# Feed-forward matmuls of a decoder layer: fp32 operands in two float32r parts in place of three bf16 parts

### What is the reference?

```python
# x: (4, 512, 256), w_gate and w_up: (768, 256), w_down: (256, 768), int32
scale = 1.0 / 127.0
gate = x @ (w_gate * scale).T
up = x @ (w_up * scale).T
h = silu(gate) * up
y = layernorm(x + h @ (w_down * scale).T)
```

### Which lines change?

The three bf16 parts of x and h become two parts of type float32r: the high part is the value rounded to that type by the write, and the low part is the rest, value minus high part. The weights are written as float32r too. The parts of h no longer have a place for each block but a ring of three slots that all batches share. The middle part's cast and the subtraction behind it are gone for x and for h.

```diff
-        wg = as_bf16(late["wg"])
-        wd = ffn[0].bitcast(BF16)[:, 0:MF * D].rearrange("p (k n) -> p k n", k=MF)
+        ffn_w = [rounded("w_gate", KT * HID, v_win_at + 4 * FFN_INT), rounded("w_up", KT * HID, v_win_at + 4 * (FFN_INT + KT * HID)),
+                 rounded("w_down", KT * HID, qkv_at)]
+        wg, wu = (w.rearrange("p (k n) -> p k n", k=KT) for w in ffn_w[0:2])
+        wd = ffn_w[2].rearrange("p (k n) -> p k n", k=MF)
...
+        SLOTS = 3
+        h_hi, h_lo = (rounded(n, SLOTS * L, arena_at + 4 * (19816 + i * SLOTS * L)).rearrange("p (s c) -> p s c", s=SLOTS)
+                      for i, n in enumerate(("h_hi", "h_lo")))
...
                     for w, o, done in ((wg, gate_bank(n), "gate_mm"), (wu, up_bank(n), "up_mm")):
                         if n >= 4:
                             pe.wait_ge(s5["h_out"].sem, n - 1)
-                        for j, part in enumerate(("x_lo", "x_mid", "x_hi")):
+                        for j, part in enumerate(("x_lo", "x_hi")):
                             for k in range(KT):
-                                i = mm(o[:], w[:, k, m * P:(m + 1) * P], parts[b % 2][part][:, k, :],
-                                       start=(j == 0 and k == 0), stop=(j == 2 and k == KT - 1))
+                                i = mm(o[:], w[:, k, m * P:(m + 1) * P], A5[b % 2][part][:, k, :],
+                                       start=(j == 0 and k == 0), stop=(j == 1 and k == KT - 1))
...
                     for t in range(TT):
-                        for j, part in enumerate(("h_lo", "h_mid", "h_hi")):
-                            i = mm(bank[6 + t // 2][:, (t % 2) * D:(t % 2 + 1) * D], parts[b % 2][part][:, m, t * P:(t + 1) * P],
-                                   wd[:, m, :], start=(m == 0 and j == 0 and t % 2 == 0), stop=(m == MF - 1 and j == 2),
+                        for j, part in enumerate((h_lo, h_hi)):
+                            i = mm(bank[6 + t // 2][:, (t % 2) * D:(t % 2 + 1) * D], part[:, n % SLOTS, t * P:(t + 1) * P],
+                                   wd[:, m, :], start=(m == 0 and j == 0 and t % 2 == 0), stop=(m == MF - 1 and j == 1),
                                    skip_group_check=True)
...
                     act.wait_ge(s5["h_out"].sem, n + 1)
-                    nc.scalar.copy(parts[u]["h_hi"][:, m, :], A5[u]["h"][:, m % 2, :]).then_inc(s5["h_split"].sem, 1)
-                    act.wait_ge(s5["h_rest"].sem, n + 1)
-                    nc.scalar.copy(parts[u]["h_mid"][:, m, :], A5[u]["h"][:, m % 2, :]).then_inc(s5["h_split"].sem, 1)
+                    nc.scalar.copy(h_hi[:, n % SLOTS, :], A5[u]["h"][:, m % 2, :]).then_inc(s5["h_hi_out"].sem, 1)
...
-                def hidden_rest(b, m, n):
-                    u = b % 2
-                    dve.wait_ge(s5["h_split"].sem, 2 * n + 1)
-                    v.tensor_tensor(A5[u]["h"][:, m % 2, :], A5[u]["h"][:, m % 2, :], parts[u]["h_hi"][:, m, :],
-                                    ALU.subtract).then_inc(s5["h_rest"].sem, 1)
-
                 def hidden_low(b, m, n):
-                    u = b % 2
-                    dve.wait_ge(s5["h_split"].sem, 2 * n + 2)
-                    v.tensor_tensor(parts[u]["h_lo"][:, m, :], A5[u]["h"][:, m % 2, :], parts[u]["h_mid"][:, m, :],
+                    dve.wait_ge(s5["h_hi_out"].sem, n + 1)
+                    v.tensor_tensor(h_lo[:, n % SLOTS, :], A5[b % 2]["h"][:, m % 2, :], h_hi[:, n % SLOTS, :],
                                     ALU.subtract).then_inc(s5["h_lo_out"].sem, 1)
```

More of the change, by code:

```diff
@@ L19 @@
 I32 = mybir.dt.int32
-BF16 = mybir.dt.bfloat16
+F32R = mybir.dt.float32r
 ALU = mybir.AluOpType
@@ L182, in layer, with next_at, rounded @@
         bank = [banks[:, i, :] for i in range(8)]
+        def next_at():
+            return (nc.sbuf_base + 31) // 32 * 32
+        def rounded(name, width, at):
+            return nc.alloc_sbuf_tensor_at(name, [P, width], F32R, offset=at)[:, :]
+        v_win_at = next_at()
         v_win = sb("v_win", [P, 2, BT, D])
@@ L187, in layer @@
         delta = sb("delta", [P, BT, D])
+        arena_at = next_at()
         arena = sb("arena", [P, 30624])
@@ L197, in layer @@
             "not_dc": (2, XH), "is_dc": (2, XH), "dc_row": (1, P),
-            "ffn_int": (2, KT * HID), "wg": (KT * HID // 2,)})
+            "ffn_int": (2, KT * HID)})
+        FFN_INT = 2 * 4 * P + 4 * HALF + KT * D + KT * 2 * D + KT * D + 2 * 2 * XH + P
         dft, idft, xq_w, xkv_w, xo_w = (late[n] for n in ("dft", "idft", "xq_w", "xkv_w", "xo_w"))
         not_dc, is_dc, dc_row = (late[n] for n in ("not_dc", "is_dc", "dc_row"))
+        qkv_at = next_at()
         qkv_w = sb("qkv_w", [P, KT, 3 * D])
         ffn = [late["ffn_int"][:, 0, :], late["ffn_int"][:, 1, :], qkv_w[:, :, :].rearrange("p k n -> p (k n)")]
-        as_bf16 = lambda w: w.bitcast(BF16)[:, 0:KT * HID].rearrange("p (k n) -> p k n", k=KT)
-        wg = as_bf16(late["wg"])
-        wd = ffn[0].bitcast(BF16)[:, 0:MF * D].rearrange("p (k n) -> p k n", k=MF)
+        ffn_w = [rounded("w_gate", KT * HID, v_win_at + 4 * FFN_INT), rounded("w_up", KT * HID, v_win_at + 4 * (FFN_INT + KT * HID)),
+                 rounded("w_down", KT * HID, qkv_at)]
+        wg, wu = (w.rearrange("p (k n) -> p k n", k=KT) for w in ffn_w[0:2])
+        wd = ffn_w[2].rearrange("p (k n) -> p k n", k=MF)
         stats = sb("stats", [P, BT, NG, 3, H])
@@ L222, in layer @@
         g1x_w = carve(arena, {"g1x_w": (KT, GH)}, at=B * NJ * D)["g1x_w"]
-        wu = as_bf16(arena[:, 29600:30624])
         g1s_w = sb("g1s_w", [P, GH])
@@ L1631, in layer @@
         A5 = []
-        for at, sg_at, h_at, split_at, xr_at, y_at, ln_at in ((2048, 4608, 9216, 19816, 10240, 0, 5632),
-                                                             (6144, 11264, 12288, 13312, 17920, 24424, 25448)):
-            a5 = carve(arena, {"x2T": (KT, L), "x_hi": (KT, L // 2), "x_mid": (KT, L // 2), "x_lo": (KT, L // 2)}, at=at)
+        for u, (at, sg_at, h_at, xr_at, y_at, ln_at) in enumerate(((2048, 4608, 9216, 10240, 0, 5632),
+                                                                  (6144, 11264, 12288, 17920, 24424, 25448))):
+            a5 = {}
+            for i, n in enumerate(("x_hi", "x_lo")):
+                a5[n] = rounded(f"{n}{u}", KT * L, arena_at + 4 * (at + i * KT * L)).rearrange("p (k c) -> p k c", k=KT)
             a5.update(carve(arena, {"sg": (2, L)}, at=sg_at))
             a5.update(carve(arena, {"h": (2, L)}, at=h_at))
-            a5.update(carve(arena, {"h_hi": (MF, L // 2), "h_mid": (MF, L // 2), "h_lo": (MF, L // 2)}, at=split_at))
             a5.update(carve(arena, {"xr": (TT, D)}, at=xr_at))
@@ L1641, in layer @@
             A5.append(a5)
[L1642 to L1645, removed]
+        SLOTS = 3
+        h_hi, h_lo = (rounded(n, SLOTS * L, arena_at + 4 * (19816 + i * SLOTS * L)).rearrange("p (s c) -> p s c", s=SLOTS)
+                      for i, n in enumerate(("h_hi", "h_lo")))
+        s5 = signals(5, {"x_turned5": 2, "hi_out": 2, "lo_out": 2, "gate_mm": 6, "up_mm": 6,
+                         "gate_silu": 6, "h_out": 6, "h_hi_out": 6, "h_lo_out": 6,
                          "y5_mm": 1, "res5": 2, "ln_st": 9, "ln_rs": 1, "y_out": 4, "stored_even": 16, "stored_odd": 16}, ())
@@ L1887, in turn @@
                     else:
-                        pe.wait_ge(s5["rest_out"].sem, s5["rest_out"].at(b, 0))
+                        pe.wait_ge(s5["lo_out"].sem, s5["lo_out"].at(b, 0))
                     for k in range(KT):
@@ L1899, in gates @@
                     elif n == 1:
-                        pe.wait_ge(s5["rest_out"].sem, s5["rest_out"].at(0, 2))
+                        pe.wait_ge(s5["lo_out"].sem, s5["lo_out"].at(0, 2))
                     elif n == 2:
@@ L1905, in gates, with down @@
                             pe.wait_ge(s5["h_out"].sem, n - 1)
-                        for j, part in enumerate(("x_lo", "x_mid", "x_hi")):
+                        for j, part in enumerate(("x_lo", "x_hi")):
                             for k in range(KT):
-                                i = mm(o[:], w[:, k, m * P:(m + 1) * P], parts[b % 2][part][:, k, :],
-                                       start=(j == 0 and k == 0), stop=(j == 2 and k == KT - 1))
+                                i = mm(o[:], w[:, k, m * P:(m + 1) * P], A5[b % 2][part][:, k, :],
+                                       start=(j == 0 and k == 0), stop=(j == 1 and k == KT - 1))
                         i.then_inc(s5[done].sem, 1)
-                def down(b, m):
+                def down(b, m, n):
                     if m == 0 and b:
@@ L1998, in _ @@
                     if n >= 2:
-                        down(*steps[n - 2])
-                down(*steps[-2])
-                down(*steps[-1])
+                        down(*steps[n - 2], n - 2)
+                for n in (len(steps) - 2, len(steps) - 1):
+                    down(*steps[n], n)
             @block.scalar
@@ L2102, in ffn_weights, with x2_high @@
```

(27 more changed lines are left out.)

### What does the profiler show before the change?

One profiled execution on the slowest core, in us unless ns is written; L12 is line 12 of the kernel. 1 busy time (PEld: TensorE's weight loads), 2 busy tenths in 40 slices (PEclk: granted clock), 3 DMA queues, 4 the chain that ended last, 5 costly groups with the idle time before them and its releaser, 6 DMA issues.

```text
span 663.7 us, 16965 instructions
## 1 busy us (share of the span) xinstructions
PE 570.7 (86%) x7446; PEld 409.4 (62%) x7446; DVE 464.9 (70%) x898; ACT 281.7 (42%) x510; POOL 118.1 (18%) x102
## 2 busy tenths in 40 slices
PE   4886889898998999887998867799999799879983
PEld 1454567676767667765544445688888665446542
DVE  1986857867786787854859999364266875676674
ACT  1766545433452344332365542333322545444541
POOL 1001520250061016000011223353000000000000
PEclk9898979999999999987999888799999899989998
DMA  6600710330051014120421117100000000000001
GB/s 182 222 3 2 232 55 4 122 105 4 8 178 44 4 34 129 35 99 34 172 84 32 33 32 243 32 1 0 1 1 1 1 0 1 1 32 1 33 21 44
DMA packets 26536, 37.50 MB, mean 57 GB/s; under 512 B 4641, under 2 KB 13602, under 8 KB 26463
## 3 DMA queue, kind: packets, MB, share of 16 engines
q1 hardware_dynamic: 26463, 36.42, 17.1%
HBM read 34.31 MB, written 2.10 MB: 55 GB/s over the span
## 4 chain that ended last, share of the span: by engine, by line
PE 20%; DVE 17%; ACT 6%; issue 6%; POOL 1%; POOLq 0%; DVEq 0%
PE bank L1805 6%; PE bank L1787 3%; PE bank L1862 2%; DVE arena L2502 2%; DVE arena L2509 2%; PE bank L1876 2%; ACT arena L2192 2%; ACT arena L2194 1%; DVE arena L2279 1%; PE bank L1908 1%; DVE arena L149 1%; ACT short L2098 1%; DVE arena L2318 1%; PE bank L1808 1%; PE bank L690 1%
## 5 line engine op out<-in xcount | busy, mean ns | idle before, releaser
L298 DVE SCALAR_TENSOR_TENSOR arena<-bank,conv_w,arena 128x511 f32<-128x511 f32 (+2 forms) x72 | 53.1, 746 | 17.3 <-ACT arena L457 14.0
L1523 POOL COPY arena<-v_win 128x256 f32<-128x256 f32 x32 | 20.2, 660 | 171.7 <-PE bank L775 171.7
L2055 ACT COPY arena<-bank 128x512 f32<-128x512 f32 x40 | 23.3, 584 | 56.0 <-PE bank L1805 37.1
L1805 PE MATMUL bank<-v_win,arena 128*128 128x256 f32 x192 | 46.0, 389 | 0.0
L1920 PE MATMUL bank<-v_win,arena 128*128 128x256 bf16 x288 | 36.1, 277 | 8.3 <-DVE arena L2522 7.3
L1190 ACT COPY arena<-bank 128x512 f32<-128x512 f32 x40 | 21.7, 589 | 48.2 <-PE bank L901 48.2
L1805 PEld LDWEIGHTS bank<-v_win,arena 128*128 128x128 f32 x192 | 37.3, 196 | 5.6 <-issue 0.4
L1787 PE MATMUL bank<-v_win,arena 128*128 128x256 f32 x128 | 33.5, 425 | 7.7 <-DVE arena L2348 4.4
L775 PE MATMUL bank<-arena 128*32 128x128 f32 x512 | 35.7, 409 | 4.9 <-ACT arena L1140 3.1
L1908 PE MATMUL bank<-arena,v_win 128*128 128x512 bf16 x144 | 35.9, 386 | 3.8 <-DVE arena L2502 1.7
L1920 PEld LDWEIGHTS bank<-v_win,arena 128*128 128x128 bf16 x288 | 28.1, 99 | 17.1 <-DVE arena L2522 8.2
(11 more groups left out here) (284 smaller groups left out, 1345.0 us busy)
## 6 DMA issues: line engine op xcount, KB each, us to landing
arena<-in_toep_w SPq DMA_DIRECT2D x32, 256.0 KB, 3.0
arena<-in_toep_l SPq DMA_DIRECT2D x32, 256.0 KB, 3.9
arena<-in_xT SPq DMA_DIRECT2D x12, 512.0 KB, 4.7
arena<-in_x SPq DMA_DIRECT2D x4, 512.0 KB, 4.0
arena<-in_ctx SPq DMA_DIRECT2D x4, 512.0 KB, 4.2
out<-arena SPq DMA_DIRECT2D x4, 512.0 KB, 2.9
qkv_w<-in_qkv_wT SPq DMA_DIRECT2D x1, 768.0 KB, 5.4
v_win<-in_w_gateT SPq DMA_DIRECT2D x1, 768.0 KB, 4.7
```

The source lines that it names most:

```text
L298: return nc.vector.scalar_tensor_tensor(out=acc[:, j:L], in0=src[:, 0:L - j], scalar=conv_w[:, m, CONV_K - 1 - j:CONV_K - j], in1=acc[:, j:L],
L1805: i = mm(oo, src[:, k, f * P:(f + 1) * P], w[:, k, :], start=(k == 0), stop=(k == KT - 1 and f > 0))
L2055: nc.scalar.copy(dst(i), bank[RING_FIRST + n % RING].rearrange("p (t c) -> p t c", c=dst(i).shape[-1]))\
```

### How long did it take before?

| | before |
|---|---|
| time, median of 3 runs | 660.46 us (660.17 to 665.36) |
| span of the profiled execution | 663.7 us |
| TensorE (PE) busy | 570.7 us, 86% |
| weight loads (PEld) busy | 409.4 us, 62% |
| VectorE (DVE) busy | 464.9 us, 70% |
| ScalarE (ACT) busy | 281.7 us, 42% |
| mean granted TensorE clock | 0.956 of full speed |
| feed-forward matmuls, gate and up (L1908), busy | 35.9 + 35.0 us, 288 instructions |
| feed-forward matmuls, down (L1920), busy | 36.1 us, 288 instructions |

### Did it help?

Run time went down by 5.5%.

| | before | after |
|---|---|---|
| time, median of 4 runs each | 661.4 us (660.2 to 665.4) | 628.3 us (623.2 to 631.0) |
| ratio, with its 95% interval | | 0.9453 (0.9402 to 0.9505) |
| span of the profiled execution | 663.7 us | 626.1 us |
| time of that execution | | 627.85 us |
| PE / PEld / DVE / ACT busy | 570.7 / 409.4 / 464.9 / 281.7 us | 540.1 / 409.9 / 444.3 / 263.7 us |

By this ratio the kernel became 5.5% faster; the two medians of the table are 33 us or 5.0% apart. A second measurement, with the kernel before 13 times and the kernel after 4 times on one chip, gave 665.8 and 624.3 us, ratio 0.9371 (0.9329 to 0.9413).

The account below looks back on a forecast made before the run. TensorE was taken to bound the feed-forward; 22 us from three batches, 5 from the first, 1.3 each from the earlier start and the tail sum to 30 us saved, giving 631 us, range 620 to 652.

Parts of the forecast that it names:

- the reason given first: Feed-forward: TensorE sets the pace, 3.9 us a steady step, 12 gate and up plus 12 down matmuls.
- a chain of 3.3 us a step: Feed-forward, beside TensorE: hidden product, cast, rest, cast, low part take 3.3 us; the change removes 1.31 us.
- Its 26.6 us for a batch of the kernel before: Feed-forward batch before: steps of 3.9 us, the turn and TensorE's wait for the residual, 26.6 us together.
- The next limit: Feed-forward after: chain of 2.0 us a step plus VectorE's once-a-batch work in its queue; about 19 us a batch.
- The earlier start: Before the first gate matmul: shorter splitting gives 1.3 us.
- the first batch: First feed-forward batch, among fp32 work: gives 5 of its 7.8 us.
- The other three batches: Three feed-forward batches after the first: 7.5 us gained for each, 22 us.
- the tail: End of the kernel: a shorter tail gives 1.3 us.
- The float32r rate: TensorE's feed-forward matmuls: float32r columns cost the bf16 rate, so a step falls to 2.6 us.
- The strongest counter-case: TensorE: float32r streams like one of two fp32 records; step 5.4 us, kernel about 695 us; slower overall 0.10.
- The milder counter-case: Down matmuls: 256 columns no longer hide weight loads of 196 to 217 ns; down 1.6 us, kernel about 640.

### Why the prediction came out right in the time and wrong in the mechanism

**The forecast was 631 us (620 to 652), and 628.3 was measured.** The forecast gain of 30 us stands against 33 between the medians, 37.6 in the profiled pair (one execution of each kernel) and 41 in the second measurement, of both kernels on one chip. The size was near the first of these and over 11 us short of the last; the reason given first was wrong, so that the nearness is in part luck.

**What set the pace before: missed.** The prediction said that TensorE sets the pace of the feed-forward, with a chain of 3.3 us a step beside it. Over a batch it is the other way round. The chain of VectorE and ScalarE (product, cast, rest, cast, low part), with the residual, the layer norm and the splitting of the next x in the same queues, took 26.66 us a batch, from one residual addition to the next; TensorE needed 24.3 and made up the rest by waiting for the residual. Over two full batches VectorE and ScalarE waited only for each other, and TensorE's waits for the residual were the sign that it was ahead. Between them, TensorE ran steps of 3.90 us without a gap, as the values it needed were there, and that stretch was read as the pace of the whole. With a third of the matmuls taken out and the chain kept, the pace stayed at 26.66 us and the kernel took 662.9 us where before took 665.8, 0.6% less. With the chain shortened and all matmuls kept it took 647.6. The step that failed compared step with step, 3.9 against 3.3, and left out VectorE's work that comes once a batch, which it counted only for the kernel after. Its 26.6 us for a batch of the kernel before hits 26.66, but supports nothing: TensorE's work plus TensorE's wait fills the distance whichever engine sets it.

**The main cause.** The shorter chain of VectorE and ScalarE freed the pace, and the fewer matmuls then used what it had freed; the gain needs both. The chain lost a cast and a subtraction a block, 6 times 1.31 us, and one of each for both halves of the next x, 1.28 and 1.22 us. By the lengths of these instructions that is 10.4 of the 10.7 us between 26.66 and the 15.93 that the short chain takes with half of the matmuls left out. That freed the pace down to TensorE's own 24.27 us, 2.4 us a batch. The fewer matmuls, worth almost nothing before, then took it on from 24.27 to 17.55, 6.7 us a batch. Measured on one chip, of the whole time: fewer matmuls alone 3 us, shorter chain alone 18, both 41 (44 with bf16 in place of float32r, which is less exact).

**The next limit: too high.** The prediction counted 19 us a batch afterwards, against 26.6 before, because VectorE's queue would come close behind. The pace is 17.55, set by TensorE (busy for all of it in one batch), and with half of its matmuls left out the chain takes 15.93. The two full distances gave 18.2 us, 9.1 each against the 7.5 counted.

**The terms of the sum.** Cut at the first gate matmul of each batch, the profiled pair shows which was too small. The earlier start gave 1.1 us (1.3 counted) and the first batch 6.3 (5 counted). The other three batches gave 30.3, where 22 and 1.3 for the tail were counted. It is the side of before that was low there: up to its last down matmul they took 87.6 us, not three times 26.6, and 57.3 afterwards, three times 19. The second batch alone took 32.0 us before: in it TensorE waited 1.7 us for VectorE's products and 3.7 for the residual.

**The float32r rate: nearly right.** The prediction took the bf16 rate, 2.6 us a step; it measured 2.77, against 2.60 with bf16. That is 24 times 0.17 us, about 4 us of TensorE's work; 2.8 of them were seen in the time. The Trainium skill ("FP8 and Floating Point Precision", TensorE Precision Notes) reads reduced-precision fp32 as 4 bytes truncated to 22 bits, against four passes for true fp32; the trace agrees in that a float32r matmul of 256 columns is one record of 0.115 us, where a true fp32 one is two records of 0.216 each (sixteen of them take 3.62 us, the last of which lasts 0.38). The strongest counter-case, a rate like one of those two records and 695 us, is thereby out.

**The weight load: larger, but hidden.** The milder counter-case was a load that 256 columns no longer cover. The loads did become nearly as long as feared, 188 ns against 196 to 217. Yet matmuls of 256 columns follow each other in 0.115 us, since the loads overlap: in the trace they are 188 ns long and start 0.12 us apart.

### What carries over to other kernels?

Measure the pace of a stage from one occurrence to the next of something that happens once a round and always at the same place of a queue, and hold each engine's own work in that round against it. Then ask which engines wait for which in that round: here VectorE and ScalarE never waited for TensorE. The engine with the largest busy share need not be the limit if two others hand a value back and forth: 24.3 us of TensorE stood against a chain of 26.66, and a third fewer matmuls brought 0.6%. When two limits lie close together, price a change by what it does to both; removing one alone shows only the distance to the other.

### What did the hardware show beyond that?

Float32r is 7% slower than bf16 on TensorE, in the same proportion at 512 columns (0.232 against 0.216 us) and at 256 (0.115 against 0.108). What causes it was not isolated. Its weight loads are twice as long. The groups of loads for the down matmuls, first of the kernel after, then of the one with two bf16 parts (busy us, mean ns):

```profile
L1933 PEld LDWEIGHTS bank<-w_down,h_hi 128*128 128x128 f32 x96 | 18.0, 188 | 0.8
```

```profile
L1933 PEld LDWEIGHTS bank<-w_down,h_hi 128*128 128x128 bf16 x96 | 9.4, 98 | 3.0
```

The Trainium skill ("TensorE: Matmul & The Clock Gate", Weight-path perf modes — Fast Weight Load (FWL) and DoubleRow) says that the fast weight load reads weights 32 bits at a time, two bf16 values, with no gain for fp32. The 188 against 98 ns agree with it if float32r is read like fp32; the loads of the true fp32 matmuls in the same trace take 190 and 218 ns (L1889, L1875). No run shows in which mode the loads ran.

The granted clock fell behind some of TensorE's waits for the residual, not behind all. In the kernel before, after 3.67 us of idle time, it was 0.60 in the 2.5 us that followed, so part of it ran at the lower level, 1.2 GHz; the first six gate matmuls there took 2.30 us where six take 1.46 at 2.4 GHz. Behind the next waits, of 0.54 and 3.08 us, it stayed at 1.00. The fall did not lengthen the pace of the kernel before: the distance is 26.66 us with it and without it. With two matmuls and the long chain the clock was 0.94 and 0.92 over a whole distance, in the kernel after 1.00.
